# First batch of a two-layer sequence kernel: five residual sums on GpSimd, statistics in two halves, later transposes

### What is the reference?

```python
def _L0_conv_ref(x, log_A, w_dt, b_dt, g_ssm, b_ssm, g_ffn, b_ffn, W1, bb1, W2, bb2):
    xn = _ln(x, g_ssm, b_ssm)                      # first normalisation, per step
    dt = softplus(einsum('bsrc,c->bsr', xn, w_dt) + b_dt)
    cs = cumsum(dt * -exp(log_A), axis=1)
    M = where(tmask, exp(cs[:, :, None, :] - cs[:, None, :, :]), 0.0)
    ssm_out = einsum('btjr,bjrc->btrc', M, xn) + x # decayed sum over the sequence, and the residual
    fn = _ln(ssm_out, g_ffn, b_ffn).reshape(b, s, d * d)   # second normalisation
    h = gelu(fn @ W1 + bb1)                        # 1024 -> 4096
    y = (h @ W2 + bb2).reshape(b, s, d, d)         # 4096 -> 1024
    return ssm_out + y
# second layer: t, p, g = Wt x, Wp x, Wg x; attention sums; z = Wz y; normalise z; add x
```

### What does the change do?

Five of the first batch's eight residual sums are done by GpSimd (blocks 0, 1, 2, 3 and 5), through a ring of four copies. In the second normalisation, and in the first as well, a tile's mean and variance are formed directly behind its statistics instead of one tile later; in the second only tiles 0 to 3 come ahead of the first three weight remainders (`low1`), and tiles 4 to 7 behind them, interleaved with the remainders of P1's activations. The transposes of the sequence's second half, eight groups of four, move from the first unit into the second and third. The sums and splits of activations for P6, P7, P5, P4 and P3 are placed one unit later in most places.

```diff
-POOL_ADDS = (1, 3, 5)
+POOL_ADDS = (0, 1, 2, 3, 5)
+BACK = 4
...
-SPLIT_HIGH = {3: (0, P6, (0,)), 4: (0, P6, (1,)), 5: (0, P6, (2,)), 6: (0, P6, (3,)), 7: (0, P5, FIRST_K), 8: (0, P5, LAST_K),
-              9: (0, P7, FIRST_K), 10: (0, P7, LAST_K), 11: (0, P4, FIRST_K), 12: (0, P4, LAST_K), 13: (0, P3, ALL_K), 100: (1, P1, ALL_K), 102: (1, P2, ALL_K), 108: (1, P6, ALL_K), 114: (1, P7, ALL_K),
+SPLIT_HIGH = {4: (0, P6, (0,)), 5: (0, P6, (1,)), 6: (0, P6, (2,)), 7: (0, P6, (3,)), 8: (0, P5, FIRST_K), 9: (0, P5, LAST_K),
+              10: (0, P7, FIRST_K), 11: (0, P7, LAST_K), 12: (0, P4, ALL_K), 13: (0, P3, ALL_K),
+              100: (1, P1, ALL_K), 102: (1, P2, ALL_K), 108: (1, P6, ALL_K), 114: (1, P7, ALL_K),
...
-S12_AT, S43_AT = 1, 5
+S12_AT, S43_AT = 2, 6
...
-    back = at("back", 104 * K, [P, len(POOL_ADDS), S])
+    back = at("back", 104 * K, [P, BACK, S])
...
-                nc.gpsimd.tensor_tensor(accp[:, :, c], back[:, i, :].rearrange("p (s c) -> p s c", s=ST),
+                nc.gpsimd.tensor_tensor(accp[:, :, c], back[:, i % BACK, :].rearrange("p (s c) -> p s c", s=ST),
...
-                nc.scalar.activation(back[:, i, :], flat(pair(C, k)), ACT.Copy).then_inc(sem["back_copied"], 1)
+                if i >= BACK:
+                    act.wait_ge(sem["radd_pool"], i - BACK + 1)
+                nc.scalar.activation(back[:, i % BACK, :], flat(pair(C, k)), ACT.Copy).then_inc(sem["back_copied"], 1)
...
             for i, (k, n) in enumerate(FN_ORDER):
+                if i == KT:
+                    high_act(0, P2, [KH - 1])
+                    step1(1)
+                elif i == KT + KH:
+                    step1(2)
                 act.wait_ge(sem["fn_tr_done"], i + 1)
...
-                elif i == KT:
-                    high_act(0, P2, [KH - 1])
-                elif i in (11, 13):
-                    step1((i - 9) // 2)
...
                 tile_stats(st, halves_of(xe[:, st, :]))
-                if st:
-                    tile_mv(0, st - 1)
+                tile_mv(0, st)
...
-            tile_mv(0, ST - 1)
...
-            for st in range(ST):
+            for st in range(SH):
                 tile_stats(st, halves_of(accp[:, st, :]))
-                if st:
-                    tile_mv(ST, st - 1)
-            tile_mv(ST, ST - 1)
+                tile_mv(ST, st)
...
             for u in range(RING):
                 low1(u)
+            for st in range(SH, ST):
+                tile_stats(st, halves_of(accp[:, st, :]))
+                tile_mv(ST, st)
+                if st > SH + 1:
+                    low_act(0, P1, (st - SH - 2,))
+            low_act(0, P1, (2, 3))
             for st in range(ACT_NORM, ST):
                 normalise(ST, st, accp[:, st, :], xn_tile(st))
-            low_act(0, P1)
             low_act(0, P2)
...
-                    if g == 0:
-                        transpose_fn(KT + 2 * k)
-                        transpose_fn(KT + 2 * k + 1)
+                    if g in (1, 2):
+                        transpose_fn(KT + KH * (g - 1) + k)
```

### Where does the old version spend its time?

The page is one execution under the profiler, slowest core; times in us unless marked ns, Lnnn a source line. Parts: engine busy times, 40 slices in busy tenths (PEclk is TensorE's granted clock), DMA queues, the critical chain, the costliest instruction groups (busy, mean ns, idle before and its releaser), DMA issues.

```text
span 1682.9 us, 19910 instructions
## 1 busy us (share of the span) xinstructions
PE 1614.1 (96%) x7324; PEld 1327.1 (79%) x7324; DVE 1153.8 (69%) x1604; ACT 662.6 (39%) x1002; POOL 145.5 (9%) x141
## 2 busy tenths in 40 slices
PE   4599999999999999999999999999999999999995
PEld 2487878888888888888887888888888888888884
DVE  4988757876987778764668768756567635674544
ACT  4385653366634333443333333343332231041234
POOL 2300000020000000001211113210000000000013
PEclk9799999999999999999999999999999999999997
DMA  7234437731387667778889868889878567655565
GB/s 268 101 113 151 167 112 225 229 122 63 114 308 255 248 237 245 262 278 291 282 302 328 275 212 303 273 277 320 281 242 299 180 214 247 201 195 193 179 255 217
DMA packets 137073, 381.29 MB, mean 227 GB/s; under 512 B 14608, under 2 KB 31248, under 8 KB 136976
## 3 DMA queue, kind: packets, MB, share of 16 engines
q1 hardware_dynamic: 136448, 380.01, 65.4%
q10 hardware_dynamic: 528, 0.00, 0.0%
HBM read 269.72 MB, written 110.23 MB: 226 GB/s over the span
## 4 chain that ended last, share of the span: by engine, by line
PE 89%; DVE 6%; issue 2%; ACT 2%; POOL 1%; DMA 1%; SPq 0%; DVEq 0%; ACTq 0%; POOLq 0%
PE A L1649 20%; PE A L1651 20%; PE A L1650 20%; PE C L1650 9%; PE C L1651 9%; PE C L1649 9%; DVE st L1120 1%; DVE hs L1186 1%; PE C L1674 1%; PE C L1667 1%; DVE wr_l L1261 1%; PE C L1719 1%; PE C L1784 0%; PE C L1800 0%; PE A L1739 0%
## 5 line engine op out<-in xcount | busy, mean ns | idle before, releaser
L1649 PE MATMUL A<-act_h,wr_h 128*128 128x512 f32 x788 | 310.2, 394 | 4.7 <-DVE stage L1356 2.9
L1651 PE MATMUL A<-act_h,wr_l 128*128 128x512 f32 x788 | 307.6, 390 | 0.0
L1650 PE MATMUL A<-act_l,wr_h 128*128 128x512 f32 x788 | 307.4, 390 | 0.0
L825 ACT ACTIVATE wr_h<-raw 128x512 fp32r<-128x512 f32 x216 | 135.5, 628 | 220.7 <-PE A L1651 140.3
L838 ACT ACTIVATE w_h<-wq 128x512 fp32r<-128x512 f32 x112 | 70.8, 632 | 362.6 <-PE C L1651 263.6
L1261 DVE TENSOR_TENSOR wr_l<-raw,wr_h 128x512 fp32r<-128x512 f32 x216 | 148.3, 687 | 67.8 <-ACT wr_h L825 66.5
L1649 PEld LDWEIGHTS A<-act_h,wr_h 128*128 128x128 f32 x788 | 148.4, 188 | 37.8 <-DVE stage L1356 3.3
L1268 DVE TENSOR_TENSOR w_l<-wq,w_h 128x512 fp32r<-128x512 f32 x112 | 77.7, 693 | 145.7 <-ACT w_h L838 145.7
L1649 PE MATMUL A<-w_h,hr_h 128*128 128x512 f32 x448 | 174.5, 389 | 1.3 <-DVE acc L1457 1.3
L1651 PE MATMUL A<-w_h,hr_l 128*128 128x512 f32 x448 | 174.3, 389 | 0.0
L1650 PE MATMUL A<-w_l,hr_h 128*128 128x512 f32 x448 | 174.3, 389 | 0.0
(11 more groups left out here) (216 smaller groups left out, 2678.7 us busy)
## 6 DMA issues: line engine op xcount, KB each, us to landing
h_raw<-left SPq DMA_DIRECT2D x112, 512.0 KB, 5.6
wq<-w SPq DMA_DIRECT2D x224, 256.0 KB, 3.6
wl<-split SPq DMA_DIRECT2D x100, 512.0 KB, 4.3
raw<-slabs SPq DMA_DIRECT2D x80, 512.0 KB, 4.2
left<-stage SPq DMA_DIRECT2D x58, 512.0 KB, 4.1
split<-item SPq DMA_DIRECT2D x50, 512.0 KB, 4.8
a<-left SPq DMA_DIRECT2D x32, 512.0 KB, 7.2
left<-a SPq DMA_DIRECT2D x32, 512.0 KB, 6.7
```

The costliest lines, as they stand in the source:

```text
L825: nc.scalar.activation(wr_h[:, g % RING, :], source1(b, q, p), ACT.Copy).then_inc(sem["w1h_ready"], 1)
L1649: nc.tensor.matmul(dst, hi, rhs_hi, start=first, stop=False, skip_group_check=onto)
L1650: nc.tensor.matmul(dst, hi, rhs_lo, start=False, stop=False, skip_group_check=onto)
L1651: return nc.tensor.matmul(dst, lo, rhs_hi, start=False, stop=last, skip_group_check=onto)
```

### How long did it take before?

| | |
|---|---|
| median of 3 runs | 1686.49 us (1686.38 to 1690.14) |
| profiled execution | 1684.7 us, span 1682.9 us |
| TensorE matmul (PE) | 1614.1 us busy, 96% of the span |
| VectorE (DVE) | 1153.8 us, 69% |
| ScalarE (ACT) | 662.6 us, 39% |
| GpSimd (POOL) | 145.5 us, 9% |
| chain that ended last | PE 89%, DVE 6%, issue 2%, ACT 2% |

### What happened to the run time?

Run time stayed within half a per cent, up by 0.35%.

The changed kernel takes 1693.34 us in the median of 6 runs (1690.83 to 1694.45), beside 1686.93 us for the kernel before in the same measurement. The ratio is 1.0035, with a 95% interval of 1.0024 to 1.0045. By these two ratios the change makes the kernel slower by 0.22 to 0.35%, about 4 to 6 us, and 1693.34 lies outside the predicted range.

The account below looks back on a forecast made before the run. The prediction took TensorE (96% busy) as the bound nearly everywhere, the change acting on the first 140 us. A start 3.4 us earlier, 1 us given back and most of the lead lost left 1 us: 1685.4 us, range 1682.3 to 1688.5.

Parts of the forecast that it names:

- TensorE is then some 2.3 us ahead: At the first feed-forward product's start: 3.4 us earlier, less 1 us given back, leaves TensorE about 2.3 us ahead.
- gave back 1 us: Second unit: it waits for VectorE's normalisation, delayed by the statistics of tiles 4 to 7; estimated cost 1 us.
- one unit's delay of VectorE's sums: VectorE's sums of activations move one unit later, about 2.7 us, against a unit clock 2.3 us earlier.
- The start: Chain up to the first feed-forward unit at 85.30 us: first transposes and first unit about 3.4 us earlier.
- The two residual sums: Start chain: two of VectorE's five residual sums removed, about 1.2 us each, so 2.4 us.
- The mean behind its own statistics: Between first statistics and first transposes (9.3 us): each mean taken directly behind its statistics gives another 1 us.
- The other side: Activations' remainders come so late that TensorE stalls in the P7 unit and at P5's sum: 1689 us; slower 0.04.
- The whole gain of 1 us: Whole kernel: most of TensorE's 2.3 us lead is lost again, leaving a net gain of 1 us.
- The dense stretch of VectorE: VectorE, 104.03 to 134.96 us: starts hardly sooner; sum expected 1 us earlier, TensorE's wait for it near 4.5 us.

### Why was the prediction wrong?

The prediction was 1685.4 us, 1 us faster, with a range from 1682.3 to 1688.5 and a chance of 0.04 for slower by over 0.3%. The kernel took 1693.34 us beside 1686.93 (ratio 1.0035, 1.0024 to 1.0045), and 0.22% more than before in a second measurement.

**The main cause.** VectorE's sum for the product P5, for which TensorE waits in either kernel, comes 5.3 us later (140.27 us in place of 134.96). Two parts of the change do that together. The split of the statistics makes the loads of four slabs of W1 late, which holds up ScalarE and then TensorE, and the new tables (`SPLIT_HIGH`, `S12_AT`, `S43_AT`) put the sums and splits of activations one unit later. With the first two slabs loaded early the ratio to before falls to 1.0011 (1.0002 to 1.0020), with the tables of before put back alone to 1.0009 (1.0000 to 1.0017), and with both to 0.9993 (0.9984 to 1.0002). Not all of the loss is the lateness of that sum: in the profiled executions, counted from VectorE's first scan, 5.6 us of 9.1 stand there, and 1.0 and 1.6 us are slow stretches of TensorE's clock behind it and near 260 us.

**The step that failed: "TensorE is then some 2.3 us ahead".** The prediction had the start 3.4 us earlier, gave back 1 us, and took the rest as TensorE's lead (its terms make 2.4). The statistics of tiles 4 to 7, put off by the change, were followed to VectorE's normalisation and from there to TensorE's wait alone. That wait was judged well (1 us forecast, 1.2 us measured). But the normalised tiles had a second customer: the loads of four slabs of W1, which go where the residual sums lie and wait for the normalisation to release the place. They were issued at 88.09 us and not at 84.64, and ScalarE, which came for the first of them 1.8 us sooner than before, stood for 2.9 us. Program order put the last four copies and the first Gelu behind that wait. TensorE waited 2.3 us for the Gelu and ran the unit behind it at half clock, 4.44 us in place of 2.72. So TensorE was 1.7 us behind at the fifth unit and 3.4 us at the sixth. The 2.3 us were too many even without the late loads: with the first two slabs loaded early the fifth unit came, counted from the first scan, 1.1 us sooner than before, and 0.2 us where the old tables were put back as well. The Trainium skill, "TensorE: Matmul & The Clock Gate", section "Architectural detail: the array is 16× 32×32, not 1× 128×128" (under "Engine queue depths"), calls ScalarE and VectorE strictly first in, first out. The trace agrees: the first of the four copies, whose transposes were done by 93.3 us, began only at 96.83, right behind the slab's.

**The places in the tables.** The prediction let one unit's delay of VectorE's sums (2.7 us) be paid by the lead of 2.3 us. The lead was gone by the fifth unit, so the delay had nothing to pay it. The sum came not 1 us earlier but 5.3 us later, and TensorE's wait for it was 3.7 us where 4.5 had been forecast, since TensorE itself was late. Taken alone, on the kernel before, the new tables put the sum 1.5 us later, counted from the first scan, and made the time 0.06% longer, with an interval that still holds zero (-0.03 to 0.15%). With the late slabs they weigh more at the sum: taking them back from the change moves it by 4.0 us, counted likewise (from 94.46 to 90.45; 3.3 us from the repeat of the change). About 1.6 us of it is the slow fifth unit (4.44 us against 2.85), which was at half clock in both profiled executions of the change and at full clock in the one with the old tables put back; why the clock held in the one and fell in the other was not settled.

**Do the two add?** At the sum they make more than their single parts: against the kernel before it comes 0.3 us later where the new tables and the late slabs are both taken out of the change, 0.9 with the tables alone left in, 1.6 with the late slabs alone left in, and 5.6 with both (4.9 in the repeat). In the times this can't be told. Against the kernel without either, the new tables cost 0.18%, the late slabs 0.16%, and both 0.29 or 0.42% by the two measurements, while each ratio is uncertain by about 0.1%.

**The start.** The prediction had the first unit 3.4 us earlier, and it was 2.3. The two residual sums left VectorE's chain as forecast (2.4 us), but the last one now waits 1.44 us for TensorE's turn of the last block, which ran at a low clock: it took 1.97 us in place of 1.09, and the granted clock from 56 to 69.6 us was 0.82 in place of 1.00. So the first statistics came 1.2 us earlier. In the repeat of the change that turn took 1.09 us, the wait was 0.56 us, and the first unit stood at 81.89 us. The mean behind its own statistics, put at 1 us, was there at the head: ScalarE's first normalisation came 2.89 us after the first statistics, 3.95 before. But ScalarE then waited 0.9 us for GpSimd's scales of the last two of its four tiles, and the way from the first statistics to the first transposes was 9.08 us in place of 9.31. Another 0.9 us had not been forecast and was luck: from the first transposes to the first unit it took 5.44 us in place of 6.35, with the granted clock at 0.62 in place of 0.53.

**The other side.** The strongest way to slower was named as remainders that come late for P7 and then the same sum, at 1689 us. The sum was the right place, but TensorE did not stall in the P7 unit in any run, and what made the sum late began forty microseconds ahead of it. The whole gain of 1 us was a difference of a lead and a delay of over 2 us each, so that an error in either was enough to turn its sign; the chance of slower should have been far above 0.04.

**What was right.** The dense stretch of VectorE up to P5's sum decides what an early start is worth. With both causes taken away the first unit still starts earlier (82.54 us, 85.30 before), and the time can't be told from that of before (ratio 0.9993, 0.9984 to 1.0002).

### What carries over to other kernels?

Before an engine's work is put off, list everything that waits for its result, the loads that want its memory too, and look for what stands behind each wait in the waiting engine's program order. A lead won at the start of a stage is worth only what the next dense engine can take over; so compare the kernel at the start of every unit, not at the first alone. When two parts of a change each eat from the same slack, take each away alone and both together: here a loss of about 0.1% was left with either taken away, and none with both.

### What did the runs show of the hardware?

A wait of 2.3 or 2.4 us in the midst of dense matmuls was followed by a unit at the 1.2 GHz level (granted clock 0.57 over 3.8 us), at a cost of 1.7 us; a wait of 1.9 us at the same place was not (granted clock 1.00 from 101.3 to 105 us). The wait for P5's sum, 3.7 us long in the changed kernel and in the one with two slabs early, was followed by a longer slow stretch in the first than in the second (granted clock 0.74 and 0.87 over 135 to 148 us). A wait of 1.8 to 2.2 us that every kernel has near 255 us was followed by a fall in both profiled executions of the changed kernel (granted clock 0.91 over 252 to 270 us; waits of 1.9 and 2.0 us) and in none of the others (1.00). A wait of TensorE could therefore cost almost twice its length here (2.3 us and 1.7 us more), and its length alone did not tell whether it would.
